# Layer 0 routing: separate powers for the two deviations of a round, and embedding rows normalised by VectorE

## What was changed

The power of a round becomes two: the first deviation of quad n at the start of GpSimd's round n, and the second deviation of quad n-3 between the two halves of the round's scatters, each over 128x4 elements with buffers and semaphores of its own. The variance for each is written by VectorE right behind its own statistics. The embedding rows are normalised by VectorE, at the head of its round, with one tensor_scalar (subtract the mean, multiply by the deviation) a tile, where ScalarE did it with an activation (scale and bias); the shift for them is no longer computed. The second kind of rows stays on ScalarE.

```diff
@@ -399,18 +399,15 @@
             return ctx.enter_context(nc.sbuf_tensor(name, shape, dt))
         filler0 = sb("filler0", [P, ROW0])
         causal = sb("causal", [P, P])
-        power = sb("power", [P, 2, QUAD])
+        power = sb("power", [P, QUAD])
         warm = sb("warm", [P, 1])
         xidx = sb("xidx", [P, TILES], I32)
         wq, wk, wv = sb("wq", [P, D]), sb("wk", [P, D]), sb("wv", [P, D])
         bq, bk, bv = sb("bq", [P, 1]), sb("bk", [P, 1]), sb("bv", [P, D])
         wr = sb("wr", [P, GROUPS, EPG0])
         br = sb("br", [P, GROUPS, EPG0])
-        st, moments = sb("st", [P, QUAD, 6]), sb("moments", [P, 4, 2, QUAD, 2])
-        ve, rstds, shifts = sb("ve", [P, 2, QUAD]), sb("rstds", [P, 4, 2, QUAD]), sb("shifts", [P, 4, 2, QUAD])
-        mv, mv1 = moments[:, :, 0], moments[:, :, 1]
-        rstd, rstd1 = rstds[:, :, 0], rstds[:, :, 1]
-        shift, shift1 = shifts[:, :, 0], shifts[:, :, 1]
+        st, mv = sb("st", [P, QUAD, 6]), sb("mv", [P, 4, QUAD, 2])
+        ve, rstd = sb("ve", [P, 4, QUAD]), sb("rstd", [P, 4, QUAD])
         xn = sb("xn", [P, 3, QUAD, D])
         xT = sb("xT", [P, 2, QUAD * P])
         qT = sb("qT", [P, 2, QUAD * P])
@@ -419,7 +416,9 @@
         lm = sb("lm", [P, 2, QUAD, P])
         nmx = sb("nmx", [P, 2, QUAD])
         psum, rsum = sb("psum", [P, 2, QUAD]), sb("rsum", [P, 2, QUAD])
-        st1 = sb("st1", [P, QUAD, 6])
+        st1, mv1 = sb("st1", [P, QUAD, 6]), sb("mv1", [P, 4, QUAD, 2])
+        ve1, rstd1 = sb("ve1", [P, 4, QUAD]), sb("rstd1", [P, 4, QUAD])
+        shift1 = sb("shift1", [P, 4, QUAD])
         x1T = sb("x1T", [P, 2, QUAD * P])
         rows = sb("rows", [P, RING, QUAD, ROW0])
 
@@ -481,8 +480,8 @@
         pT, pQK, pV, pL, pR, pG, pC = ps[0], ps[1], [ps[2], ps[3]], ps[4], ps[5], ps[6], ps[7]
         PLACES = SUPER * CLASSES
         ROUTE_B, ROUTE_C = 23, 4
-        s = sems("a_const a_made a_fill a_dests a_steps a_st a_mv a_ve a_rstd a_shift a_xn a_pT a_xT a_pQ a_pK a_pV a_qT a_kT "
-                 "a_pL a_max a_prob a_den a_rsum a_vs a_pR a_h a_st1 a_mv1 a_xn1 a_pT1 a_x1T a_pG a_logit "
+        s = sems("a_const a_made a_fill a_dests a_steps a_st a_mv a_ve a_rstd a_xn a_pT a_xT a_pQ a_pK a_pV a_qT a_kT "
+                 "a_pL a_max a_prob a_den a_rsum a_vs a_pR a_h a_st1 a_mv1 a_ve1 a_rstd1 a_shift1 a_xn1 a_pT1 a_x1T a_pG a_logit "
                  "r_worth r_spread r_a r_less r_exp r_b r_chosen r_fresh r_carry r_low r_high r_tags r_counted r_c r_slots t_step "
                  "t_table t_seam t_reached t_source",
                  dma="a_load a_xload a_spare a_expw a_got0 a_got1 a_got2 a_got3 a_got4 a_got5 a_got6 a_got7 "
@@ -499,14 +498,6 @@
 
             if n >= bufs:
                 eng.wait_ge(sem, done(n - bufs))
-
-        def made_at(n):
-
-            return n + 2
-
-        def sets(n):
-
-            return slice(0 if n + 1 < N else 1, 2 if n - 3 >= 0 else 1)
 
         def tiles(n):
 
@@ -549,16 +540,17 @@
                         out=H[:, i, :], out_offset=None, in_=A["L0_tok_w"],
                         in_offset=bass.IndirectOffsetOnAxis(ap=xidx[:, i:i + 1], axis=0)).then_inc(got[n % 8], 16)
 
-            def deviations(n):
-
-                both = sets(n)
-                pool.wait_ge(s["a_ve"], made_at(n))
-                if n >= 3:
-                    pool.wait_ge(s["a_xn"], done(n - 3))
-                if n >= 7:
-                    pool.wait_ge(s["a_xn1"], done(n - 7))
-                nc.gpsimd.tensor_tensor(rstds[:, (n + 1) % 4, both], ve[:, both], power[:, both],
-                                        ALU.pow).then_inc(s["a_rstd"], 1)
+            def deviation(n):
+
+                pool.wait_ge(s["a_ve"], done(n))
+                reuse(pool, s["a_xn"], n, 4)
+                nc.gpsimd.tensor_tensor(rstd[:, n % 4, :], ve[:, n % 4, :], power[:], ALU.pow).then_inc(s["a_rstd"], 1)
+
+            def deviation1(n):
+
+                pool.wait_ge(s["a_ve1"], done(n))
+                reuse(pool, s["a_xn1"], n, 4)
+                nc.gpsimd.tensor_tensor(rstd1[:, n % 4, :], ve1[:, n % 4, :], power[:], ALU.pow).then_inc(s["a_rstd1"], 1)
 
             def scatter(n, part):
 
@@ -629,13 +621,14 @@
             fetch(0)
             fetch(1)
 
-            deviations(-1)
             more = {0: (2, 3), 1: (4,), 2: (5,), 3: (6, 7), 4: (8, 9), 5: (10, 11), 6: (12, 13), 7: (14,), 8: (15,)}
             for n in range(0, N + 8):
+                if n < N:
+                    deviation(n)
                 if 0 <= n - 8:
                     scatter(n - 8, range(0, QUAD // 2))
-                if n < N + 3:
-                    deviations(n)
+                if 0 <= n - 3 < N:
+                    deviation1(n - 3)
                 for m in more.get(n, ()):
                     fetch(m)
                 if n == 1:
@@ -697,19 +690,10 @@
                 act.wait_ge(s["a_pR"], done(n))
                 nc.scalar.copy(H[:, tiles(n), :].rearrange("p i d -> p (i d)"), pR[:]).then_inc(s["a_h"], 1)
 
-            def normalised(n):
-
-                act.wait_ge(s["a_shift"], made_at(n - 1))
-                reuse(act, s["a_pR"], n, 3)
-                for j in range(QUAD):
-                    last = nc.scalar.activation(xn[:, n % 3, j, :], H[:, n * QUAD + j, :], ACT.Identity,
-                                                bias=shift[:, n % 4, j:j + 1], scale=rstd[:, n % 4, j:j + 1])
-                last.then_inc(s["a_xn"], 1)
-
             def normalised1(n):
 
                 r = n % RING
-                act.wait_ge(s["a_shift"], made_at(n + 3))
+                act.wait_ge(s["a_shift1"], done(n))
                 if n >= RING:
                     act.wait_ge(sent[r], 16 * QUAD * PICKS0 * (n // RING))
                 for j in range(QUAD):
@@ -729,8 +713,6 @@
                 nc.scalar.activation(prob[:], work[:], ACT.Exp).then_inc(s["r_exp"], 1)
 
             for n in range(0, N + 6):
-                if 0 <= n - 1 < N:
-                    normalised(n - 1)
                 if 0 <= n - 4 < N:
                     normalised1(n - 4)
                 if 0 <= n - 1 < N:
@@ -767,29 +749,21 @@
                     last = V.bn_stats(st[:, j, :], H[:, n * QUAD + j, :])
                 last.then_inc(s["a_st"], 1)
                 dve.wait_ge(s["a_st"], done(n))
-                if n >= 4:
-                    dve.wait_ge(s["a_shift"], made_at(n - 5))
                 for j in range(QUAD):
                     last = V.bn_aggr(mv[:, n % 4, j, :], st[:, j, :])
                 last.then_inc(s["a_mv"], 1)
-
-            def variances(n):
-
-                both = sets(n)
-                if n + 1 < N:
-                    dve.wait_ge(s["a_mv"], done(n + 1))
-                if n - 3 >= 0:
-                    dve.wait_ge(s["a_mv1"], done(n - 3))
-                if n >= 0:
-                    dve.wait_ge(s["a_rstd"], made_at(n - 1))
-                V.tensor_scalar_add(ve[:, both], moments[:, (n + 1) % 4, both, :, 1], EPS).then_inc(s["a_ve"], 1)
-
-            def shifted_by(n):
-
-                r, both = (n + 1) % 4, sets(n)
-                dve.wait_ge(s["a_rstd"], made_at(n))
-                V.scalar_tensor_tensor(shifts[:, r, both], moments[:, r, both, :, 0], -1.0, rstds[:, r, both], ALU.mult,
-                                       ALU.mult).then_inc(s["a_shift"], 1)
+                dve.wait_ge(s["a_mv"], done(n))
+                reuse(dve, s["a_rstd"], n, 4)
+                V.tensor_scalar_add(ve[:, n % 4, :], mv[:, n % 4, :, 1], EPS).then_inc(s["a_ve"], 1)
+
+            def normalised(n):
+
+                dve.wait_ge(s["a_rstd"], done(n))
+                reuse(dve, s["a_pR"], n, 3)
+                for j in range(QUAD):
+                    last = V.tensor_scalar(xn[:, n % 3, j, :], H[:, n * QUAD + j, :], mv[:, n % 4, j, 0:1],
+                                           rstd[:, n % 4, j:j + 1], ALU.subtract, ALU.mult)
+                last.then_inc(s["a_xn"], 1)
 
             def maxima(n):
 
@@ -814,11 +788,19 @@
                     last = V.bn_stats(st1[:, j, :], H[:, n * QUAD + j, :])
                 last.then_inc(s["a_st1"], 1)
                 dve.wait_ge(s["a_st1"], done(n))
-                if n >= 1:
-                    dve.wait_ge(s["a_shift"], made_at(n + 2))
                 for j in range(QUAD):
                     last = V.bn_aggr(mv1[:, n % 4, j, :], st1[:, j, :])
                 last.then_inc(s["a_mv1"], 1)
+                dve.wait_ge(s["a_mv1"], done(n))
+                reuse(dve, s["a_rstd1"], n, 4)
+                V.tensor_scalar_add(ve1[:, n % 4, :], mv1[:, n % 4, :, 1], EPS).then_inc(s["a_ve1"], 1)
+
+            def shifts1(n):
+
+                dve.wait_ge(s["a_rstd1"], done(n))
+                reuse(dve, s["a_xn1"], n, 4)
+                V.scalar_tensor_tensor(shift1[:, n % 4, :], mv1[:, n % 4, :, 0], -1.0, rstd1[:, n % 4, :], ALU.mult,
+                                       ALU.mult).then_inc(s["a_shift1"], 1)
 
             def logits(n):
 
@@ -998,6 +980,8 @@
```

(8 more changed lines are left out.)

## What the kernel has to compute

```
h = take(tok_w, x)                                   # x: 64 x 128 indices, rows of 128
n = (h - mean(h)) / sqrt(var(h) + 1e-5)              # first deviation of a row
q, k, v = n @ Wq + bq, n @ Wk + bk, n @ Wv + bv
logits = q @ k.T, masked above the diagonal, per tile of 128 tokens
h = h + n + (softmax(logits, axis=queries) / sqrt(128)) @ v
n1 = (h - mean(h)) / sqrt(var(h) + 1e-5)             # second deviation of a row
gp = softmax(n1 @ Wr + br); ep = softmax(n1 @ Wgate + bgate)   # 4 groups, 4 experts each
out = sum over chosen experts e of weight_e * (silu(n1 @ W1[e]) * (n1 @ W3[e])) @ W2[e]
h = h + out
```

## The kernel as it stood

| | before |
|---|---|
| time, median of 3 runs (lowest to highest) | 1930.64 us (1929.28 to 1932.09) |
| the profiled execution: its time, its span | 1932.48 us, 1930.8 us |
| mean granted TensorE clock, share of full speed | 0.909 |
| busy over the span: TensorE, VectorE, ScalarE, GpSimd | 1644.1, 1054.9, 912.1, 956.2 us |

### Profiler output for the unedited kernel

One profiled execution on the slowest core, in us unless ns is written; L12 is line 12 of the kernel. 1 busy time (PEld: TensorE's weight loads), 2 busy tenths in 40 slices (PEclk: granted clock), 3 DMA queues, 4 the chain that ended last, 5 costly groups with the idle time before them and its releaser, 6 DMA issues. The chain is left out here.

```text
span 1930.8 us, 44942 instructions
## 1 busy us (share of the span) xinstructions
PE 1644.1 (85%) x13854; PEld 1424.1 (74%) x13854; DVE 1054.9 (55%) x3384; ACT 912.1 (47%) x1864; POOL 956.2 (50%) x988
## 2 busy tenths in 40 slices
PE   5888608999999999999999697999766549999990
PEld 3555408999999999999999464666655438888880
DVE  2576774555555555555553593888578812222214
ACT  4666504444454444444443385666544324444440
POOL 7887773333333455333335552334177745555551
PEclk9989758999999999999999798999866569999995
DMA  3333212221122222212211384333411017666648
GB/s 102 110 116 105 73 60 58 60 58 52 52 52 58 62 67 66 53 53 63 52 41 35 111 292 177 100 104 103 121 51 39 16 44 199 179 167 164 175 125 269
DMA packets 202679, 187.27 MB, mean 97 GB/s; under 512 B 26839, under 2 KB 169189, under 8 KB 200530
## 3 DMA queue, kind: packets, MB, share of 16 engines
q1 hardware_dynamic: 163728, 129.48, 24.0%
q0 software_dynamic: 30128, 46.52, 8.3%
q10 hardware_dynamic: 8594, 8.40, 1.3%
HBM read 114.39 MB, written 78.99 MB: 100 GB/s over the span
## 5 line engine op out<-in xcount | busy, mean ns | idle before, releaser
L1274 POOL DMA_INDIRECT YT<-e_y_t,e_place x131 | 132.7, 1013 | 383.7 <-DVE e_y_t L1444 383.7
L1346 PE MATMUL ps<-w,e_g_t 128*128 (+1 forms) x2256 | 300.3, 276 | 0.0
L1375 ACT ACTIVATE e_gate_t<-ps 128x512 f32<-128x512 f32 x282 | 168.4, 597 | 273.2 <-PE ps L1315 272.4
L1315 PE MATMUL ps<-e_xT,e_w1s 128*128 128x128 f32 x2096 | 278.1, 276 | 0.4 <-ACT e_xT L1382 0.4
L1322 PE MATMUL ps<-e_xT,e_w3s 128*128 128x128 f32 x2096 | 277.7, 276 | 0.0
L1346 PEld LDWEIGHTS ps<-w,e_g_t 128*128 128x128 f32 x2256 | 274.2, 192 | 2.7 <-issue 1.2
L1315 PEld LDWEIGHTS ps<-e_xT,e_w1s 128*128 128x128 f32 x2096 | 256.3, 193 | 0.7 <-ACT e_xT L1382 0.7
L1322 PEld LDWEIGHTS ps<-e_xT,e_w3s 128*128 128x128 f32 x2096 | 256.0, 193 | 0.0
L2422 POOL DMA_INDIRECT YT<-i_y_t,i_place x160 | 155.4, 971 | 168.8 <-DVE i_y_t L2480 81.5
L1430 DVE TENSOR_TENSOR e_g_t<-e_gate_t,ps 128x512 f32<-128x512 f32 x282 | 193.6, 687 | 45.5 <-PE ps L1322 40.8
L2446 ACT ACTIVATE i_h_t<-ps,i_b_t 128x320 f32<-128x320 f32 x256 | 131.8, 527 | 180.3 <-PE ps L2512 178.9
(11 more groups left out here) (313 smaller groups left out, 2826.5 us busy)
## 6 DMA issues: line engine op xcount, KB each, us to landing
i_w<-in_L_ffn_W SPq DMA_DIRECT2D x64, 512.0 KB, 5.1
f_bd<-BD SPq DMA_DIRECT2D x128, 128.0 KB, 2.7
BD<-d_pos SPq DMA_DIRECT2D x15, 1024.0 KB, 4.9
w<-in_L_ffn_W SPq DMA_DIRECT2D x48, 256.0 KB
XS<-filler SPq DMA_DIRECT2D x32, 325.0 KB
i_x<-XS SPq DMA_DIRECT2D x64, 130.0 KB
YT<-filler SPq DMA_DIRECT2D x32, 256.0 KB
d_got<-YT SPq DMA_DIRECT2D x16, 512.0 KB, 5.9
```

Source lines behind the costliest of these rows:

```text
L1274: nc.gpsimd.indirect_dma_start(out=YT0, out_offset=bass.IndirectOffsetOnAxis(ap=place[:, n % RING:n % RING + 1], axis=0), in_=y[:, n % RIN ...
L1315: last = nc.tensor.matmul(p1[p][:, bass.ts(c, P)], of, xT[:, n % 2, :], start=True, stop=True)
L1346: last = nc.tensor.matmul(py[v % 3][:, 0:D], g[:, p, c, :], w2[:, e, c, :].rearrange("p o d -> p (o d)"), start=(c == 0), stop=(c == CH - 1))
L1375: nc.scalar.activation(gate[:, p], p1[p][:], ACT.Silu).then_inc(s["e_gate"], 1)
```

## Measured

Change in run time: -0.24%.

The kernel after took 1927.07 us (median of 10 runs, 1924.02 to 1929.20) against 1931.5 us for the kernel before in the same number of runs (1929.28 to 1935.06): a ratio of 0.9976, interval 0.9968 to 0.9985. It is 0.24% faster, some 4.4 us, where 0.1% had been forecast; the time lies inside the forecast range. The profiled execution had a span of 1923.9 us, 6.9 less than before.

What follows compares the result with a forecast made beforehand. GpSimd was taken to set the length of the changed stage: +2.5 us for powers, -2 for the first wait, about -2 for the loop, -1.5 us in all, giving 1929.0 us, likeliest range 1923.5 to 1936.5 us.

Steps and rivals of the forecast that it cites:

- GpSimd gets 5 us more work: In the changed stage, cutting 12 powers of 128x8 into 24 of 128x4 raises GpSimd's power time from 28.5 to 33.5 us.
- The other half, +2.5 us: Half of the 5 us of added powers falls where GpSimd is saturated and lengthens the stage by 2.5 us.
- The first wait is worth 2 us: GpSimd's first waits shorten by about 2 us, as the first power no longer waits for the second four tiles.
- The loop is worth about 2 us: A faster loop through ScalarE, TensorE and VectorE, with variances ready earlier, saves about 2 us, mainly in the second half.
- 0.6 us of ScalarE's 1.65 us: In every second round, only about 0.6 us of ScalarE's 1.65 us less work can come out, because of TensorE's transposes.
- VectorE's added work costs 0.3 us in a round with picks, and may slow GpSimd: VectorE's normalisation ahead of the transposes costs about 0.3 us; 64 added instructions might slow GpSimd's descriptor work 0.05 us each.
- slow case, 1936.6 us: Waits stay as long, powers add 5 us, slowed descriptor work adds 3 us, the first wait saves 2 us: 1936.6 us.
- fast case, 1925.5 us: All 10.1 us of GpSimd's waits for variances vanish while powers add 5 us: 1930.6 + 5 - 10.1 = 1925.5 us.
- 10.1 us of waits for variances: Over the first 310 us GpSimd waited 10.1 us for variances, 7.7 us of it from 100 us on.

## Looking back

### Why the prediction was right in its sign and too small

**What the change did.** The kernel became 0.24% faster (ratio 0.9976, 0.9968 to 0.9985), and the stage that it touches ended 5.6 us earlier, at 287.75 us. The main cause is that moving the embedding rows' normalisation from ScalarE to VectorE let the loop of ScalarE, TensorE and VectorE, which makes the variances and routing results that GpSimd waits for, arrive sooner, and that this loop, not GpSimd's work, set the pace of the stage's second half. With that part alone, and the single power left as it was, the kernel had the whole gain (0.9979, 0.9970 to 0.9988), the last variance came 6.7 us earlier (215.31 against 222.01 us), and the stage ended at 286.66 us. With the separate powers alone it was slower than before (1.0012, 1.0003 to 1.0021). The prediction gave 0.56 to a change within 0.2% and 0.22 to a gain of more; the measured 0.24% is just in the second class, and its interval, 0.15 to 0.32%, reaches into the first.

**GpSimd gets 5 us more work: right.** Its powers took 28.5 us before and 33.8 us after, because one power of 128x8 takes 1.67 us and two of 128x4 take 2.1 us. Half of the added time was to fill waits, and in the later rounds it did: seven idle powers, 7.6 us, in the kernel before moved the end of its stage by -0.2 us. The other half, +2.5 us where GpSimd has no waits, was not measured by itself; at its 33rd scatter GpSimd was 1.5 us behind the kernel before (150.63 against 149.09 us). In the kernel after there was almost no wait left to hide work, and 7.3 us of idle powers moved the end by 5.6 us.

**The first wait is worth 2 us: wrong.** With the separate powers alone that wait of 2.1 us was gone and the stage still ended at 294.01 us, 0.7 us later than before. The saving came back in later waits, the four longest of 1.2 to 2.5 us each, since the loop arrived no sooner. The prediction added up GpSimd's work and waits; what the end of the stage follows is the last release by the loop plus the queue behind it. From the last variance waited for to the end of the stage it was 71.3 us in the kernel before and 71.6 us in the kernel after. That the terms for the powers and the first wait, +2.5 and -2 us, add up to 0.5 us, near those 0.7 us, is luck.

**The loop is worth about 2 us: the term that was mis-sized.** At the last variance the loop was 5.8 us ahead (216.18 against 222.01 us), and GpSimd's waits for VectorE fell from 12.6 to 1.5 us. One part of the prediction's mechanism was there. It said that 0.6 us of ScalarE's 1.65 us would come out in a round without routing picks, because TensorE's other matmuls stand ahead of the transposes: TensorE's wait ahead of the queries fell from 1.23 to 0.68 us. It put nothing on the rounds ahead of the first picks, and it left out the granted clock. Here are stretches of two rounds (length, busy times of TensorE, weight loads, VectorE, ScalarE, GpSimd, then the granted clock), the first of them in the kernel before and then four in a row in the kernel after; the other three of the kernel before took 27.3 to 27.6 us, all at 0.88:

```profile
110.45:137.79 27.34, 22.86 (x116) 15.27 (x113) 19.37 (x87) 17.27 (x51) 22.03 (x21) 0.88 0.35 109
```

```profile
104.77:135.07 30.30, 25.06 (x113) 16.44 (x113) 21.73 (x96) 14.56 (x43) 24.62 (x25) 0.83 0.34 104
135.07:161.44 26.37, 22.09 (x113) 14.58 (x113) 21.96 (x97) 14.34 (x43) 21.58 (x22) 0.94 0.35 110
161.44:188.45 27.01, 23.00 (x113) 15.65 (x113) 21.81 (x97) 14.45 (x43) 22.33 (x23) 0.87 0.35 108
188.45:214.17 25.72, 22.03 (x123) 15.51 (x123) 19.56 (x78) 14.34 (x43) 20.42 (x21) 0.93 0.38 116
```

At the start of these four the loop was already 5.7 us ahead (104.77 against 110.45 us). Most of that came ahead of the first picks, from ScalarE's copy of the first rows of H out of PSUM to that of the fifth: 44.3 us before (34.55 to 78.80) and 39.7 us after (34.12 to 73.86). Three of those four rounds ran at the full granted clock in both kernels and gave 2.3 us; the fourth took 12.7 us at 0.87 before and 10.5 us at 1.00 after. In the first of the four stretches 3.0 us of the lead were lost. There VectorE waited for GpSimd, whose queue waited for nothing longer than the 0.3 us between its instructions:

```profile
119.58 0.16 DVE L802 SCALAR_TENSOR_TENSOR shift<-mv,rstd 128x4 f32<-128x4 f32 x1 [4.86 <-POOL rstd L553]
```

The last three stretches won 3.1 us back: 0.3 us in the one at 0.87, near the clock of the kernel before, which is what the prediction's two figures (0.6 us out, 0.3 us back) add up to, and 0.9 and 1.9 us in those at 0.94 and 0.93. That the clock has a price was shown by itself: matmuls added to the kernel before, where TensorE had stood idle, took the granted clock of these stretches from 0.88 to 0.93 to 1.00, two rounds from 27.3 to about 25 us, and the kernel to 0.9946 (0.9932 to 0.9959) of its time. The Trainium skill says in "TensorE: Matmul & The Clock Gate", section "What's actually happening", that the array is throttled to 1.2 GHz by default and that activity releases it to 2.4 GHz; the trace agrees, with the queries' pair of matmuls at 2.08 us behind an idle stretch and at 1.02 us without one. How the 5.8 us divide between ScalarE's shorter work and the clock was not measured, nor whether the move to VectorE raised the clock: over all four stretches the kernel after took 109.4 us, with a clock on both sides of 0.88, and the kernel before 109.6 us.

**VectorE's added work costs 0.3 us in a round with picks, and may slow GpSimd: partly.** The four tensor_scalar instructions take 1.1 us where ScalarE's activations took 1.65 us, and in the rounds with picks ScalarE's copy waited 0.55 us for the transposes. GpSimd's scatters did not suffer: 1000 ns each on the mean against 998 ns. That VectorE's part costs 0.3 us was not measured by itself. The prediction's slow case, 1936.6 us, had that slowing and unchanged waits, and neither came; its fast case, 1925.5 us with all waits gone, was the nearer one, as 11.1 of 12.6 us did go. It counted 10.1 us of waits for variances, where 9.8 us were that and another 2.8 us were waits for VectorE's tags.

**What stays open.** The stage explains 5.6 us of the 6.9 us between the two profiled spans. The rest lies behind the stage and within what single runs differ by; it was not followed.

### What to carry to other kernels

A queue that looks full is not yet the bottleneck: GpSimd's instructions and the gaps between them filled 272 of 293 us here, and yet short waits for the loop set the second half. Find the last wait in such a queue, see what releases it, and count the time from there. A saving ahead of that wait was worth nothing here while the releasing instruction came no sooner, and 7.6 us of work added ahead of it cost nothing. Where TensorE stands idle for some microseconds in each turn of a loop, price the slower matmuls behind the idle time too. Added matmuls helped here inside the idle time and ahead of the operand that ended it, and hurt between that operand and the work on the path; each place was tried in one kernel only.

### What was not expected of the hardware

The granted clock was the largest lever in the stage: six useless matmuls every second round gave 8.4 us of a stage of 293 us, more than the change itself, with 8.0 us more matmul time on TensorE over the kernel (1652.1 against 1644.1 us) and nothing less to do anywhere. In the kernel after, the same six matmuls stood behind the idle time: they ran at the low clock, held the queries 4.6 us beyond their operand in one round, and the stage ended 8.7 us later.

One GpSimd power costs 1.05 us on 128x4 and 1.67 us on 128x8: half the width saved only 37%. A straight line through the two puts 0.43 us on the instruction, whatever its width; that is an estimate from two widths.
